# Graph kernel on Trainium2: head outputs beside the next set's transposes, scores on their own, scores kept negated

## The chip, the cores and the metric

The kernel runs on the 8 cores of one Trainium2 chip. Each core takes 8 of the 64 graphs with a copy of all weights, and no core waits for another. The metric is the device time of the slowest core in microseconds; the kernel before takes 455.14 us in the median of three runs (453.97 to 456.85).

## The reference, cut to what matters

Six layers run over `x` (64 graphs of 128 nodes with 384 features): three directed graph convolutions, two bilinear ones, and one attention layer, which is the part that the change touches. Ahead of each block stands a layer norm with a maximum against zero; after it the residual is added.

```python
q = _split_heads(input_graph @ Wq + bq)      # 12 heads of 32
k = _split_heads(input_graph @ Wk + bk)
v = _split_heads(input_graph @ Wv + bv)
scores = einsum('bhqd,bhkd->bhqk', q, k) / sqrt(32)
scores = scores + beta * adj_e
scores = where(adj_e > 0, scores, -9000000000000000.0)
probs = softmax(scores, axis=-1)
out = einsum('bhqk,bhkd->bhqd', probs, v)
```

## The kernel before, in words

A core works on its 8 graphs in two halves of 4 graphs (`HALVES`, `GROUP`). Everything is float32; the dense products are made of three matmuls on rounded high and low parts (`product`, lines 109 to 111). Five engines run hand-written streams in parallel and meet at semaphores: TensorE (PE) does matmuls and transposes into eight PSUM banks, VectorE (DVE), ScalarE (ACT) and GpSimd (POOL) take them out, SyncE (SP) issues all DMAs.

Layers 0 to 4 run half by half up to about 349 us of the span. The attention layer is the rest. It has 16 units, `v` = 0 to 15: two sets of heads for each of 8 graphs (`SETS` = 2, `UNITS` = 16), six heads to a unit. A unit goes through these steps, and the letters are used below:

- **S**, `head_score` (L547): six score matmuls, each with 32 rows of contraction (one head) and 128 columns, written to the two banks of `head_bank` that belong to the set. A float32 matmul of this kind is two instructions in the trace, so S is 12 rows. `begin_scores` waits until VectorE has read the scores of unit `v - 2` (`heads_ready`).
- `take_head_scores` on VectorE (L1109): six `tensor_tensor_reduce` add `edge_bias` (beta times the adjacency, or the mask value), write `scores` and reduce each row to its maximum. After each three of them a `tensor_scalar` (L1116) turns the maximum's sign, since the exponential wants the negative maximum as its bias; only then `heads_ready` is raised.
- `head_exponent` on ScalarE (L782): six exponentials in place, three for each of the two tiles of the set.
- **T**, `transpose_prob` (L560): six transposes of 128 x 128, three to each bank of `probsT_bank`. `take_probsT` copies the first bank out on ScalarE (L772), the second on VectorE (L1121).
- **O**, `output` (L575): six products of the transposed probabilities with 33 columns of values (32 and a column of ones that gives the row sum), 12 rows in the trace. They go into one bank, O{g}, for both sets of a graph.
- `finish` on VectorE (L1128, L1130, L1136), once for a graph: reciprocal of the sums, product, residual. The second of them raises `head_out_ready`, which frees the bank; the third raises `y_ready`, which lets SyncE store the graph.

S of unit `v + 2` is issued right after T of unit `v`. `OUTPUTS_IN` says with which unit which outputs go: before, both sets of a graph go with the even unit two after the graph's first; the first set stands between the transposes of that unit, the second between the scores of that unit. `FILLS_AFTER` puts the remaining projections behind even units: **M** (two of the six query and key mixes of the second half, 18 matmuls of 512 columns) behind units 0, 2 and 4, **V** (a value projection, 9 matmuls of 384 columns) behind units 6, 8, 10 and 12.

Fills and O banks share a ring of two banks (`RING`, `ring_bank`): an item may start when the item two places ahead of it has been taken out (`ring_free`, `leaves`). The ring's order is O0, M2, M3, O1, M4, M5, O2, V0, O3, V1, and for the second half O0, V2, O1, V3, O2, O3.

```python
for v in range(UNITS):
    outputs = OUTPUTS_IN.get(v, [])
    beside_transposes, beside_scores = outputs[:-1], outputs[-1:]
```

## Time and profile before

| | us |
|---|---|
| median of three runs, slowest core | 455.14 (453.97 to 456.85) |
| span of the profiled execution, core 6, the slowest | 453.0 |
| spans of the other cores in that execution | 450.3 to 452.8 |
| PE busy | 415.9 (92% of the span) |
| DVE busy | 328.2 (72%) |
| ACT busy | 161.8 (36%) |
| from the first S (350.8) to the end | 102.2 |

The profile is of one execution. A span runs from a core's first to its last instruction; the execution itself also has what lies around the span, and the page gives no separate time for it, so the span is set against the median of the runs, from which it differs by 2.1 us. The granted clock is 1.00 at TensorE's full 2.4 GHz and 0.50 at 1.2 GHz. A matmul's listed duration includes draining, so the pace of a stream is read from the distance between the starts of rows.

### The profile page before, as it was taken

The page shows a single profiled execution, that of the slowest core. Times are in us where ns is not written, and L with a number is a line of the kernel's source. Part 1 is how long each engine was busy: PE and PEld are TensorE (multiplying, and loading weights), DVE is VectorE, ACT ScalarE, POOL GpSimd, SP SyncE. Part 2 cuts the span into 40 slices and gives each one's busy share as a digit, 9 for nine tenths or more (in the row PEclk, how much of TensorE's full clock was granted, in tenths as well). Part 3 has the DMA queues.
Part 4 walks back from the last instruction along what each step waited for, and adds up shares of the span by engine and source line. Part 5 has one row for each costly group of instructions (what it writes and reads, how often), then busy time and mean ns, then how long its engine had stood idle before and what let it go on. Part 6 is the DMA issues. An engine that isn't in the chain of part 4 may idle for free.

```text
span 453.0 us, 6563 instructions; the slowest of 8 cores (450.3 to 453.0 us)
## 1 busy us (share of the span) xinstructions
PE 415.9 (92%) x2264; PEld 365.1 (81%) x2264; DVE 328.2 (72%) x1005; ACT 161.8 (36%) x367; POOL 134.5 (30%) x176
## 2 busy tenths in 40 slices
PE   5999949979989999689999979999599999999996
PEld 4998948968978989668887958978578788888886
DVE  3887797798797786898587977659988634453544
ACT  2344214242110142305344333144063755343442
POOL 1216655643721115924610621002602500000000
PEclk9699969979989999979999989999889998886867
DMA  7997022000040000040000040000000000000000
GB/s 214 266 291 157 2 69 90 0 1 0 1 158 0 1 1 1 0 158 1 0 2 2 0 157 1 0 1 0 2 0 0 1 2 17 20 17 20 17 19 35
DMA packets 9040, 19.55 MB, mean 43 GB/s; under 512 B 1584, under 2 KB 5808, under 8 KB 8880
## 3 DMA queue, kind: packets, MB, share of 16 engines
q1 hardware_dynamic: 9008, 19.14, 14.4%
q8 instruction: 18, 0.29, 0.3%
q14 instruction: 14, 0.11, 0.1%
HBM read 17.57 MB, written 1.57 MB: 42 GB/s over the span
## 4 chain that ended last, share of the span: by engine, by line
PE 79%; DVE 15%; ACT 2%; DMA 2%; issue 1%; SPq 0%; DVEq 0%
PE bank L109 17%; PE bank L110 16%; PE bank L111 16%; PE bank L547 5%; DVE features L852 5%; PE bank L575 5%; PE bank L375 3%; PE bank L376 3%; PE bank L319 3%; PE bank L560 3%; PE bank L347 2%; PE bank L471 2%; DMA raw_weights<-in_weights 2%; DVE row_max L870 1%; PE bank L366 1%; DVE u L1013 1%
## 5 line engine op out<-in xcount | busy, mean ns | idle before, releaser
L109 PE MATMUL bank<-weights_high,hT 128*128 128x384 f32 x288 | 110.4, 383 | 9.4 <-DVE value L1000 5.1
L110 PE MATMUL bank<-weights_low,hT 128*128 128x384 f32 x288 | 103.9, 361 | 0.0
L111 PE MATMUL bank<-weights_high,hT 128*128 128x384 f32 x288 | 103.6, 360 | 0.0
L109 PEld LDWEIGHTS bank<-weights_high,hT 128*128 128x128 f32 x288 | 60.3, 209 | 12.1 <-DVE value L1000 5.4
L110 PEld LDWEIGHTS bank<-weights_low,hT 128*128 128x128 f32 x288 | 60.4, 210 | 1.7
L111 PEld LDWEIGHTS bank<-weights_high,hT 128*128 128x128 f32 x288 | 59.7, 207 | 0.0
L859 DVE TENSOR_TENSOR proj<-bank,directed_bias 128x384 f32<-128x384 f32 x72 | 38.5, 552 | 17.2 <-PE bank L111 17.2
L109 PE MATMUL bank<-hT,weights_high 128*128 128x512 f32 x108 | 45.4, 420 | 0.0
L1215 POOL TENSOR_TENSOR weights_low<-raw_weights,weights_high 128x1152 fp32r<-128x1152 f32 x15 | 42.5, 2864 | 8.2 <-ACT weights_high L634 8.2
L645 ACT ACTIVATE hT<-bank 128x384 fp32r<-128x384 f32 x48 | 21.5, 487 | 63.5 <-PE bank L319 63.5
L782 ACT ACTIVATE scores<-scores,head_max 128x128 f32<-128x128 f32 x96 | 30.0, 390 | 37.6 <-DVE head_max L1116 37.6
L1109 DVE CUSTOM_DVE_ANT_0 scores<-bank,edge_bias 128x128 f32<-128x128 f32 x96 | 22.7, 286 | 28.5 <-issue 23.8
L111 PE MATMUL bank<-hT,weights_low 128*128 128x512 f32 x108 | 43.1, 399 | 0.0
L110 PE MATMUL bank<-hT,weights_high 128*128 128x512 f32 x108 | 43.1, 399 | 0.0
L852 DVE SCALAR_TENSOR_TENSOR features<-h,features 128x384 f32<-128x384 f32 x24 | 34.7, 1489 | 0.0
L1231 POOL TENSOR_TENSOR inv<-var,minus_half 128x1 f32<-128x1 f32 x24 | 15.6, 649 | 61.4 <-DVE var L917 61.4
L844 DVE SCALAR_TENSOR_TENSOR hT<-bank,hT 128x384 fp32r<-128x384 f32 x48 | 24.8, 552 | 11.7 <-ACT hT L645 11.7
L575 PE MATMUL bank<-head_value,probsT 128*128 128x33 f32 x192 | 33.0, 274 | 0.0
L575 PEld LDWEIGHTS bank<-head_value,probsT 128*128 128x128 f32 x192 | 29.1, 209 | 4.7 <-issue 0.6
L640 ACT ACTIVATE h<-features,pre_shift,pre_rstd 128x384 f32<-128x384 f32 x28 | 17.6, 697 | 38.6 <-DVE pre_shift L839 38.6
L1208 POOL TENSOR_TENSOR pre_rstd<-pre_var,minus_half 128x2 f32<-128x2 f32 x16 | 12.2, 765 | 56.9 <-DVE pre_var L834 56.9
L1272 POOL TENSOR_TENSOR std<-var,half_const 128x2 f32<-128x2 f32 x8 | 6.1, 767 | 76.1 <-DVE var L1042 76.1
(123 smaller groups left out, 799.6 us busy)
## 6 DMA issues: line engine op xcount, KB each, us to landing
raw_weights<-in_weights SPq DMA_DIRECT2D x18, 576.0 KB, 7.3
out<-features SPq DMA_DIRECT2D x8, 192.0 KB, 1.9
directed_bias<-in_directed_bias SPq DMA_DIRECT2D x1, 1152.0 KB, 13.4
features<-in_x SPq DMA_DIRECT2D x4, 192.0 KB, 5.3
features<-in_x SPq DMA_DIRECT2D x1, 768.0 KB, 13.2
directed_bias<-in_directed_bias SPq DMA_DIRECT2D x1, 576.0 KB, 12.2
directed_gamma<-in_directed_gamma SPq DMA_DIRECT2D x1, 576.0 KB, 15.0
directed_beta<-in_directed_beta SPq DMA_DIRECT2D x1, 576.0 KB, 10.5
```

Of the source, the lines that this page charges most:

```text
L109: pe.matmul(out, left[0], right[0], start=start, stop=False)
L110: pe.matmul(out, left[0], right[1], start=False, stop=False)
L111: return pe.matmul(out, left[1], right[0], start=False, stop=stop)
L547: last = pe.matmul(head_bank[j][:, c * NODES:(c + 1) * NODES], qkT[rows, n, 0, c, g, :], qkT[rows, n, 1, c, g, :], start=True, stop=True)
L575: last = pe.matmul(ring_of(n, f"O{g}")[:, k * WIDE:(k + 1) * WIDE], probsT[:, g % 2, k % ROW_TILES, k // ROW_TILES, :], head_value[:, n, g ...
L645: act.activation(hT[:, t % HALVES, :, 0, g, :], hT_bank_of(t, g)[:, 0:FEATS].rearrange("p (c n) -> p c n", c=CHUNKS), ACT.Relu).then_inc(h ...
L782: last = act.activation(scores[:, g % 2, k, :], scores[:, g % 2, k, :], ACT.Exp, bias=head_max[:, g % 2, k // ROW_TILES, j:j + 1])
L844: dve.scalar_tensor_tensor(hT[:, t % HALVES, :, 1, g, :], hT_bank_of(t, g)[:, 0:FEATS].rearrange("p (c n) -> p c n", c=CHUNKS), 0.0, hT[:, ...
L852: dve.scalar_tensor_tensor(at, h[:, t % HALVES, g, :], 0.0, at, ALU.max, ALU.add).then_inc(x_updated, 1)
L859: dve.tensor_tensor(proj[:, g, m, :], w_bank[m][:, 0:FEATS], d_bias[:, t // HALVES, m, :], ALU.add)\
L1109: last = dve.tensor_tensor_reduce(scores[:, g % 2, c * ROW_TILES + j, :], head_bank[j][:, c * NODES:(c + 1) * NODES], edge_bias[:, graph(n ...
L1215: pool.tensor_tensor(low[:, at], raw[:, at], high[:, at].bitcast(F32), ALU.subtract).then_inc(split_done, 1)
```

## The change

Two things change. First the order of TensorE's instructions in the attention layer: every unit from 1 to 15 now takes the outputs of the unit just before it, all between its transposes, and its scores run without anything between them. The last unit's outputs still stand alone at the end. Second, the sign of the scores: the query projection is scaled by the negative factor with a negative bias, `edge_bias` is built negated, VectorE reduces with the minimum, which is then already the negative of the row maximum, and ScalarE's exponential reads the scores with `scale=-1.0`. The two sign turns a unit (L1116) and their waits fall away. One `tensor_scalar` of 128 x 1 (`minus_edge`) is added early in the kernel, at the start of the second layer.

The streams of ScalarE, GpSimd and SyncE keep their instructions in the same order, and so does the ring.

```diff
-OUTPUTS_IN = {2 * (n * GROUP + g) + 2: [(n, g, s) for s in range(SETS)] for n in range(HALVES) for g in range(GROUP)}
-
-OUTPUTS_IN |= {UNITS - 1 + s: [(HALVES - 1, GROUP - 1, s)] for s in range(SETS)}
+OUTPUTS_IN = {(n * GROUP + g) * SETS + s + 1: (n, g, s) for n in range(HALVES) for g in range(GROUP) for s in range(SETS)}
...
                 for v in range(UNITS):
-                    outputs = OUTPUTS_IN.get(v, [])
-                    beside_transposes, beside_scores = outputs[:-1], outputs[-1:]
-                    for heads in beside_transposes:
-                        begin_outputs(*heads)
+                    if v:
+                        begin_outputs(*OUTPUTS_IN[v])
                     for i in range(of_unit):
                         transpose_prob(v, i)
-                        for heads in beside_transposes:
-                            output(*heads, i)
-                    for heads in beside_scores:
-                        begin_outputs(*heads)
+                        if v:
+                            output(*OUTPUTS_IN[v], i)
                     if v + SETS < UNITS:
                         begin_scores(v + SETS)
-                    for i in range(of_unit):
-                        if v + SETS < UNITS:
+                        for i in range(of_unit):
                             head_score(v + SETS, i)
-                        for heads in beside_scores:
-                            output(*heads, i)
                     for item in FILLS_AFTER.get(v, ()):
                         fill(*item)
...
-                               ACT.Identity, bias=(qk_bias[:, 1, c:c + 1] if m else q_bias_scaled[:, c:c + 1]),
-                               scale=(1.0 if m else HEAD_SCALE)).then_inc(qk_ready, 1)
+                               ACT.Identity, bias=(qk_bias[:, 1, c:c + 1] if m else minus_q_bias[:, c:c + 1]),
+                               scale=(1.0 if m else -HEAD_SCALE)).then_inc(qk_ready, 1)
...
                         last = act.activation(scores[:, g % 2, k, :], scores[:, g % 2, k, :], ACT.Exp,
-                                              bias=head_max[:, g % 2, k // ROW_TILES, j:j + 1])
+                                              bias=minus_max[:, g % 2, k // ROW_TILES, j:j + 1], scale=-1.0)
...
                     for c in range(ROWS):
                         last = dve.tensor_tensor_reduce(scores[:, g % 2, c * ROW_TILES + j, :],
                                                         head_bank[j][:, c * NODES:(c + 1) * NODES],
-                                                        edge_bias[:, graph(n, g), :], 1.0, LOWEST, ALU.add, ALU.max,
-                                                        head_max[:, g % 2, c, j:j + 1])
-                    last.then_inc(head_max_done, 1)
-                    of_tile = head_max[:, g % 2, :, j]
-                    dve.wait_ge(head_max_done, v * TILES + part + 1)
-                    dve.tensor_scalar(of_tile, of_tile, -1.0, None, ALU.mult).then_inc(heads_ready, 1)
+                                                        edge_bias[:, graph(n, g), :], 1.0, HIGHEST, ALU.add, ALU.min,
+                                                        minus_max[:, g % 2, c, j:j + 1])
+                    last.then_inc(heads_ready, 1)
...
-                    for n, g, s in OUTPUTS_IN.get(v, []):
-                        if s == SETS - 1:
-                            finish(n, g)
+                    if v and OUTPUTS_IN[v][2] == SETS - 1:
+                        finish(*OUTPUTS_IN[v][0:2])
                 finish(1, GROUP - 1)
...
-                    dve.tensor_scalar(q_bias_scaled[:, :], qk_bias[:, 0, :], HEAD_SCALE, None, ALU.mult).then_inc(q_bias_ready, 1)
+                    dve.tensor_scalar(minus_q_bias[:, :], qk_bias[:, 0, :], -HEAD_SCALE, None, ALU.mult).then_inc(q_bias_ready, 1)
+                    dve.tensor_scalar(minus_edge[:, :], edge[:, :], -1.0, None, ALU.mult).then_inc(minus_edge_ready, 1)
```

Place 1, TensorE in units 1 and 2, before. L560 is T, L547 is S, L575 is O; the first piece is S of unit 1's place and the start of T of unit 2, the second the start of the scores issued behind T of unit 2.

```order
1545 L547 MATMUL bank<-qkT 128x128 [waits heads_ready,qk_ready]
1546 L547 MATMUL bank<-qkT 128x128 x5
1547 L560 MATMUL bank<-ident,scores 128x128 [waits pT_ready_dve,pT_ready_act,head_exp_done,qk_ready,head_value_ready]
1548 L575 MATMUL bank<-head_value,probsT 128x33
...
1557 L547 MATMUL bank<-qkT 128x128 [waits qk_ready,heads_ready,pT_ready_dve,pT_ready_act]
1558 L575 MATMUL bank<-head_value,probsT 128x33
1559 L547 MATMUL bank<-qkT 128x128
1560 L575 MATMUL bank<-head_value,probsT 128x33
```

The same place after; L558 is T, L545 is S, L573 is O there.

```order
1539 L558 MATMUL bank<-ident,scores 128x128 [waits pT_ready_dve,pT_ready_act,head_exp_done,qk_ready,head_value_ready]
1540 L573 MATMUL bank<-head_value,probsT 128x33
...
1551 L545 MATMUL bank<-qkT 128x128 [waits heads_ready,qk_ready]
1552 L545 MATMUL bank<-qkT 128x128 x5
1553 L558 MATMUL bank<-ident,scores 128x128 [waits pT_ready_act,head_exp_done,pT_ready_dve]
1554 L573 MATMUL bank<-head_value,probsT 128x33
...
1565 L545 MATMUL bank<-qkT 128x128 [waits heads_ready,qk_ready]
1566 L545 MATMUL bank<-qkT 128x128 x5
```

The outputs have moved out of unit 2's scores; unit 1, which had none before, has one set between its transposes, unit 2 the other. The first output now waits for the probabilities of the unit just before it.

Place 2, VectorE, one unit without `finish`, before:

```order
638 L1121 COPY probsT<-bank 128x384 [waits pT_in_psum]
639 L1109 ISA scores,head_max<-bank,edge_bias 128x128 [waits edge_bias_ready,heads_in_psum]
640 L1109 ISA head_max 128x1
...
644 L1109 ISA head_max 128x1
645 L1116 TENSOR_SCALAR head_max<-head_max 128x3 [waits head_max_done]
646 L1109 ISA scores,head_max<-bank,edge_bias 128x128
...
652 L1116 TENSOR_SCALAR head_max<-head_max 128x3 [waits head_max_done]
653 L1121 COPY probsT<-bank 128x384 [waits pT_in_psum]
```

The same place after; L1100 is the reduction and L1109 the copy there.

```order
633 L1109 COPY probsT<-bank 128x384 [waits pT_in_psum]
634 L1100 ISA scores,minus_max<-bank,edge_bias 128x128 [waits edge_bias_ready,heads_in_psum]
635 L1100 ISA minus_max 128x1
...
644 L1100 ISA scores,minus_max<-bank,edge_bias 128x128
645 L1100 ISA minus_max 128x1
646 L1109 COPY probsT<-bank 128x384 [waits pT_in_psum]
```

The six reductions are the same in number and shape, and the two sign turns with their waits are gone.

## Rows read from the trace of the kernel before

**Rows 1.** The profile page: the span, and TensorE's line of the busy times

```profile
span 453.0 us, 6563 instructions; the slowest of 8 cores (450.3 to 453.0 us)
PE 415.9 (92%) x2264; PEld 365.1 (81%) x2264; DVE 328.2 (72%) x1005; ACT 161.8 (36%) x367; POOL 134.5 (30%) x176
```

**Rows 2.** Busy time by stretch from T of one odd unit to the next

```profile
365.61:379.23 13.62, 13.62 (x79) 11.22 (x78) 5.63 (x33) 5.85 (x16) 0.00 (x0) 0.87 0.05 16
379.23:392.89 13.66, 13.66 (x79) 11.25 (x78) 5.63 (x33) 5.85 (x16) 0.00 (x0) 0.88 0.04 15
392.89:403.95 11.06, 11.06 (x71) 9.74 (x70) 5.63 (x33) 5.16 (x15) 0.00 (x0) 0.85 0.01 1
403.95:415.64 11.69, 11.69 (x70) 10.14 (x69) 5.63 (x33) 4.97 (x15) 0.00 (x0) 0.79 0.05 19
415.64:427.44 11.80, 11.80 (x70) 10.28 (x69) 5.54 (x33) 5.08 (x15) 0.00 (x0) 0.79 0.05 17
427.44:439.15 11.71, 11.71 (x70) 10.23 (x69) 5.72 (x34) 5.04 (x15) 0.00 (x0) 0.79 0.05 18
439.15:445.33 6.18, 5.92 (x49) 5.36 (x48) 2.92 (x17) 3.22 (x9) 0.00 (x0) 0.82 0.09 32
```

**Rows 3.** Timeline of TensorE: start, length, line, shape

```profile
360.52 0.94 PE L547 MATMUL bank<-qkT 32*128 32x128 f32 x12
361.39 0.50 PE L109 MATMUL bank<-hT,weights_high 128*128 128x512 f32 x1
...
367.22 0.33 PE L560 MATMUL bank<-ident,scores 128*128 128x128 f32 x1
367.39 0.31 PE L575 MATMUL bank<-head_value,probsT 128*128 128x33 f32 x2
...
369.05 0.48 PE L547 MATMUL bank<-qkT 32*128 32x128 f32 x2
...
373.70 0.77 PE L109 MATMUL bank<-hT,weights_high 128*128 128x512 f32 x1
```

**Rows 4.** Timeline of TensorE: a value projection at full clock, and what follows it

```profile
357.77 0.44 PE L109 MATMUL bank<-weights_high,hT 128*128 128x384 f32 x1
...
359.44 0.49 PE L319 MATMUL bank<-ident,h 128*128 128x128 f32 x3
```

**Rows 5.** TensorE alone by stretch: length, busy, granted clock, DMA share, GB/s

```profile
367.22:369.05 1.83, 1.83 (x20) 1.00 0.01 4
...
412.61:415.64 3.03, 3.03 (x10) 0.50 0.03 8
...
448.30:449.20 0.90, 0.90 (x5) 0.50 0.00 0
```

**Rows 6.** Timeline of VectorE in units 1 and 2

```profile
367.48 0.29 DVE L1109 CUSTOM_DVE_ANT_0 scores<-bank,edge_bias 128x128 f32<-128x128 f32 x1 [0.46 <-PE bank L547]
367.69 0.08 DVE L1109 DVE_READ_ACCUMULATOR2_ANT head_max<- 128x1 f32 x1
...
373.50 0.29 DVE L1109 CUSTOM_DVE_ANT_0 scores<-bank,edge_bias 128x128 f32<-128x128 f32 x1 [3.81 <-issue]
...
375.16 0.23 DVE L1128 RECIPROCAL inv_sum<-bank 128x12 f32<-128x12 f32 x1
375.42 0.56 DVE L1130 TENSOR_TENSOR h<-bank,inv_sum 128x384 f32<-128x384 f32 x1
```

**Rows 7.** Timeline of ScalarE: the exponentials of unit 3

```profile
368.44 1.86 ACT L782 ACTIVATE scores<-scores,head_max 128x128 f32<-128x128 f32 x6 [1.56 <-DVE head_max L1116]
```

**Rows 8.** Timeline of TensorE in units 14 and 15

```profile
441.82 0.33 PE L560 MATMUL bank<-ident,scores 128*128 128x128 f32 x1
...
445.33 0.88 PE L560 MATMUL bank<-ident,scores 128*128 128x128 f32 x6 [0.26 <-ACT probsT L772]
446.04 3.16 PE L575 MATMUL bank<-head_value,probsT 128*128 128x33 f32 x24
```

**Rows 9.** Timeline of VectorE: the last graph's finish

```profile
449.24 0.23 DVE L1128 RECIPROCAL inv_sum<-bank 128x12 f32<-128x12 f32 x1 [2.17 <-PE bank L575]
```

More of the change, by code:

```diff
@@ L54 @@
 MASKED = -9000000000000000.0
-LOWEST = -3.4028234663852886e38
+LOWEST, HIGHEST = -3.4028234663852886e38, 3.4028234663852886e38
 FIRST_FILLS = [(0, what) for what in ("T0", "T1", "T2", "T3", "M0", "M1", "M2", "M3", "M4", "M5")]
@@ L65 @@
 FILLS_AFTER |= {MIXES + 2 * g: [(1, f"V{g}")] for g in range(GROUP)}
-OUTPUTS_IN = {2 * (n * GROUP + g) + 2: [(n, g, s) for s in range(SETS)] for n in range(HALVES) for g in range(GROUP)}
-OUTPUTS_IN |= {UNITS - 1 + s: [(HALVES - 1, GROUP - 1, s)] for s in range(SETS)}
+OUTPUTS_IN = {(n * GROUP + g) * SETS + s + 1: (n, g, s) for n in range(HALVES) for g in range(GROUP) for s in range(SETS)}
 RING = FIRST_FILLS + FILLS_BEFORE
 for unit_nth in range(UNITS + 1):
-    RING += [(n, f"O{g}") for n, g, s in OUTPUTS_IN.get(unit_nth, []) if s == 0]
+    RING += [(n, f"O{g}") for n, g, s in (OUTPUTS_IN[unit_nth],) if s == 0] if unit_nth else []
     RING += FILLS_AFTER.get(unit_nth, [])
@@ L148, in build @@
         v_bias, qk_bias = sb("v_bias", [P, FEATS]), sb("qk_bias", [P, 2, CHUNKS])
-        q_bias_scaled, edge = sb("q_bias_scaled", [P, CHUNKS]), sb("edge", [P, 1])
+        minus_q_bias, edge, minus_edge = sb("minus_q_bias", [P, CHUNKS]), sb("edge", [P, 1]), sb("minus_edge", [P, 1])
         head_value = sb("head_value", [P, HALVES, GROUP, HEADS, WIDE])
@@ L225, in build @@
             sem("q_bias_ready"), sem("ones_ready"), sem("masked_part_done"), sem("edge_bias_ready"), sem("bias_added"))
+        minus_edge_ready = sem("minus_edge_ready")
         qk_in_psum, qk_ready, head_value_in_psum, head_value_ready = (
             sem("qk_in_psum"), sem("qk_ready"), sem("head_value_in_psum"), sem("head_value_ready"))
-        heads_in_psum, head_max_done, heads_ready, head_exp_done = (
-            sem("heads_in_psum"), sem("head_max_done"), sem("heads_ready"), sem("head_exp_done"))
+        heads_in_psum, heads_ready, head_exp_done = sem("heads_in_psum"), sem("heads_ready"), sem("head_exp_done")
         pT_in_psum, pT_ready_act, pT_ready_dve = sem("pT_in_psum"), sem("pT_ready_act"), sem("pT_ready_dve")
@@ L582, in attention @@
                 for v in range(UNITS):
-                    outputs = OUTPUTS_IN.get(v, [])
-                    beside_transposes, beside_scores = outputs[:-1], outputs[-1:]
-                    for heads in beside_transposes:
-                        begin_outputs(*heads)
+                    if v:
+                        begin_outputs(*OUTPUTS_IN[v])
                     for i in range(of_unit):
                         transpose_prob(v, i)
-                        for heads in beside_transposes:
-                            output(*heads, i)
-                    for heads in beside_scores:
-                        begin_outputs(*heads)
+                        if v:
+                            output(*OUTPUTS_IN[v], i)
                     if v + SETS < UNITS:
                         begin_scores(v + SETS)
-                    for i in range(of_unit):
-                        if v + SETS < UNITS:
+                        for i in range(of_unit):
                             head_score(v + SETS, i)
-                        for heads in beside_scores:
-                            output(*heads, i)
                     for item in FILLS_AFTER.get(v, ()):
                         fill(*item)
-                for heads in OUTPUTS_IN[UNITS]:
-                    begin_outputs(*heads)
-                    for i in range(of_unit):
-                        output(*heads, i)
+                begin_outputs(*OUTPUTS_IN[UNITS])
+                for i in range(of_unit):
+                    output(*OUTPUTS_IN[UNITS], i)
             pe.wait_ge(built, 7)
@@ L1096, in make_edge_bias @@
             def make_edge_bias():
-                dve.tensor_scalar(edge_bias[:, :, :], adj_t[:, :, :], 0.0, MASKED, ALU.is_le, ALU.mult)\
+                dve.tensor_scalar(edge_bias[:, :, :], adj_t[:, :, :], 0.0, -MASKED, ALU.is_le, ALU.mult)\
                    .then_inc(masked_part_done, 1)
                 dve.wait_ge(masked_part_done, 1)
-                dve.scalar_tensor_tensor(edge_bias[:, :, :], adj_t[:, :, :], edge[:, 0:1], edge_bias[:, :, :],
+                dve.wait_ge(minus_edge_ready, 1)
+                dve.scalar_tensor_tensor(edge_bias[:, :, :], adj_t[:, :, :], minus_edge[:, 0:1], edge_bias[:, :, :],
                                          ALU.mult, ALU.add).then_inc(edge_bias_ready, 1)
```

2 lines of the change are left out of this document (1 added, 1 removed).

## Prediction

> **What bounds the kernel now.** I read the page first: TensorE is busy for 415.9 of 453.0 us [rows 1], so the span can only fall where TensorE's own work gets shorter or its waits go. Then I cut the attention layer into stretches that each run from T of one odd unit to T of the next [rows 2]. In the six full stretches (13.62, 13.66, 11.06, 11.69, 11.80 and 11.71 us) TensorE is busy all the time, while VectorE works 5.5 to 5.7 us and ScalarE 5.0 to 5.9 us. So there TensorE is the path, and the others have about half of the time free. The third thing to see is the granted clock: 0.87, 0.88, 0.85, then 0.79 three times. TensorE loses its clock in a stretch in which it never rests.
>
> The timeline says what that work consists of [rows 3]. S alone, 12 rows, goes from 360.52 to 361.39: 0.87 us. The pair of M goes from 361.39 to 365.61: 4.22 us. T and S of unit 1 take 365.61 [rows 2] to 367.22, 1.61 us. T with O between the transposes takes 367.22 to 369.05: 1.83 us. S with O between the scores takes 369.05 to 373.70: 4.65 us, for six scores and six outputs, 0.775 us a couple. Yet a score alone is 0.87 / 6 = 0.145 us, and an output alone is two rows of 3.16 / 24 = 0.13 us, 0.26 us [rows 8]. The couple costs 0.37 us more than its parts. Both streams are regular and nothing is waited for, so the loss comes with every change between a score, on 32 rows of the array, and an output, on 128. The pair of M behind it takes from 373.70 to 379.23, 5.53 us instead of 4.22, part of it at half clock. A V takes 1.67 us at full clock [rows 4] and 3.03 us at 0.50 [rows 5].
>
> **The change part by part: the order.** I cost one pair of units, then each stretch.
>
> Before, a pair without its fill is 1.61 + 1.83 + 4.65 = 8.09 us. After, it is twice T with O and S alone: 2 x (1.83 + 0.87) = 5.40 us. That is 2.69 us less for the same instructions: twelve changes between the array's two shapes inside the mixed part become one change in and one out per S, and these lie already within the 0.87 and 1.83.
>
> The fills come back to full clock if the thin part no longer loses it: a pair of M 4.22 us, a V 1.67 us. I take that, since T, S and T with O, which is all the new order has between fills, stand ahead of each mixed part before and the clock falls only well into that mixed part.
>
> New waits. The outputs of a graph now end with T of the even unit, S and the fill follow at once, and `finish`, which frees the O bank, still stands behind that unit's reductions on VectorE. From the end of S: 0.26 us until VectorE starts (367.22 to 367.48), six reductions at 0.21 us each (367.48 to 367.69) or 1.26 us, the reciprocal 0.26 us and the product 0.56 us [rows 6], and an estimated 0.15 us for the handovers: 2.5 us. Who needs that bank? In the ring, the second M of units 2 and 4, which could start 4.22 / 2 = 2.11 us after S: it waits 0.39 us. Behind a V it is the next unit's O: O2 (first half) for unit 7, O3 for unit 9, O0 for unit 11, O1 for unit 13, the one named being that whose `finish` must be through. T of these units could start 1.67 us after S and starts at 2.5: it waits 0.83 us, and all of TensorE behind it. Before, these banks had a unit more time. The last one, O3 of the second half in unit 15, follows V3 in the ring and is free.
>
> Other waits that the new order tightens: T with O of a unit needs both copies of the unit just before. VectorE's copy takes about as long as a 384-column product, 0.56 us, and S gives it 0.87 us of cover; if the cover went, each unit would pay the difference. The exponentials of a unit start 368.44 - 367.22 = 1.22 us after S and take 1.86 us [rows 6, 7]; the T that needs them comes after a fill, one T with O and one S, at least 1.67 + 1.83 + 0.87 = 4.37 us later, so about 1.2 us of slack. I cost both at nothing.
>
> So a stretch with M is 5.40 + 4.22 + 0.39 = 10.01 us, and one with V 5.40 + 1.67 + 0.83 = 7.90 us. Against the stretches [rows 2]:
> with M: 13.62 - 10.01 = 3.61 and 13.66 - 10.01 = 3.65, together 7.26 us.
> With V: 3.16, 3.79, 3.90 and 3.81, together 14.66 us.
>
> The end. From T of 13 to T of 15 it is 6.18 us [rows 2], 439.15 to 441.82 for T and S and 3.51 us from there to 445.33, in which TensorE has hardly work left and T of 15 waits for ScalarE, whose exponentials of unit 15 wait for VectorE [rows 8]. After: 1.83 + 0.87 + 3.51, less 0.20 for one sign turn, 6.01 us: 0.17 less. From T of 15 to the last reciprocal it is 449.24 - 445.33 = 3.91 us [rows 8, 9]. After: T with O 1.83, then VectorE's copy, which nothing covers now, 0.56, then 12 rows of O at 0.13, 1.58: 3.97 us, 0.06 more. TensorE is half idle there and may be at half clock; five rows of O in 0.90 us at 0.50 [rows 5], 0.18 us each, would add 0.6, and I take half of it, 0.3. What follows the reciprocal, 3.76 us to the end of the span, stays.
>
> **The sign.** Reductions before: heads of unit 4 start at 373.50, the reciprocal behind the two sign turns at 375.16, 1.66 us, of which six reductions are 1.26 [rows 6]; two turns are 0.40 us of VectorE, 0.20 each. In the full stretches VectorE has over 5 us free, so it counts only where VectorE is waited for, and there it is in the sums above. In units 0 and 1 TensorE waits little; between 0 and 0.4 us may be gained, and I take none. The minimum in place of the maximum is not in this trace. The same form of instruction as a maximum is 0.21 us; between 0.21 and the 0.56 of a 384-column product, I take 0.21. A scale of -1 in the exponential replaces a scale of 1, none. `minus_edge` is one small operation: between 0 and 0.56 us, I take 0.2, as for the reciprocal's 0.23.
>
> **The sum.** 7.26 + 14.66 + 0.17 - 0.06 - 0.3 - 0.2 = 21.5 us. The span falls from 453.0 to 431.5 us. The median of the runs stands 2.1 us above the profiled span, so the time is 455.1 - 21.5 = 433.6 us.
>
> **The rivals.** (A) The clock still falls. For it: it falls in busy but thin work, and the new order is thin for 5.4 us, with a wait of 0.83 us added. Against it: T with O ran at 1.00 in the row shown [rows 5], and each mixed part was entered at full clock. If it falls once in each of six stretches, a fill costs again 3.03 - 1.67 = 1.36 us or 5.53 - 4.22 = 1.31 us, six times 1.34 is 8 us, and T or S at half clock some more: 442 us.
> The Trainium skill, "TensorE: Matmul & The Clock Gate", section "HAM oscillation — how this bites in real kernels", lays such losses to pauses in which the engine has nothing to do. The trace goes further, since the clock fell in stretches with no pause [rows 2]. By the page alone only the new short waits could bring a fall, and the time stays 433.6; by the row thin work can do it too, and then A's 442 holds.
>
> (B) The handovers become the bound. T of every unit now hangs on the unit just before, on both copying engines, and ScalarE takes its copy behind the exponentials in its queue. For it: my 2.5 us chain shows that a wait of this kind decides four stretches already. Against it: the slack of 1.2 us. If the chain is 1 us longer than I have it, six stretches give back 6 us: 439.6 us.
>
> (C) Slower than before: the clock falls in the thin part and the fills no longer bring it back. Place: units 1 to 13. With O at 0.18 instead of 0.13 a row, T with O grows by that ratio to 2.5 us, S at most to 1.74, a pair to 8.5; M doubles at most to 8.4 and V is 3.03. A stretch with M is 16.9 us, 3.3 more than before, one with V 11.5, about as before: 6.5 us slower, 461.6 us. It decides only if all fills run at half clock. Against it: before, a full-clock row follows every half-clock fill, as shares of 0.79 to 0.88 show. A minimum that takes over 0.44 us would make VectorE the bound (12 x 0.44 + 2.6 = 7.9 us a stretch), but the sign of a comparison is a small thing to cost that.
>
> **How the numbers follow.** My forecast 0.76; A, wholly or in some stretches, 0.14; B 0.08; C 0.01; the minimum 0.01. A change of under about 1%, 4.5 us, is what a measurement of this kernel can hardly tell from none. The forecast, A and B all lie over 1% below before: faster 0.98, within 1% 0.01, slower 0.01. The range: if the new waits do not show (4 x 0.83 + 2 x 0.39 = 4.1 us), the sum is 429.5, which I hold unlikely, so the low end is 430.0. The high end is 441.0, which takes in B and most of A.
>
> **What would show it.** In the changed profile T with O should take 1.83 us and S 0.87 us in every unit; stretches from T of one odd unit to the next should be 10.0 and 7.9 us, at a granted clock of 1.00; TensorE should stand idle for 0.8 us ahead of T in units 7, 9, 11 and 13, released by VectorE's product in `finish`, and 0.4 us within M in units 2 and 4. No row of the sign turn is left and reductions are 0.21 us apart. The forecast is wrong if fills after unit 2 run at 0.50, if T waits for ScalarE's copy or exponentials before unit 15, or if the stretches before the attention layer move by more than 1 us.

## The result and the profile after

The changed kernel takes 433.86 us in the median (432.26 to 434.56), against 455.27 us for the kernel before in the same comparison: a ratio of 0.9532 with a 95% interval of 0.9513 to 0.955. The profiled execution has a span of 432.8 us on core 3; the other cores lie between 428.2 and 431.5 us. The forecast was 433.6 us.

The page's first lines after, which answer to [rows 1]:

```profile
span 432.8 us, 6533 instructions; the slowest of 8 cores (428.2 to 432.8 us)
...
PE 390.0 (90%) x2264; PEld 344.2 (80%) x2264; DVE 323.2 (75%) x974; ACT 161.5 (37%) x367; POOL 134.7 (31%) x176
```

TensorE issues as many matmuls as before and is busy 25.9 us less. Busy time by stretch, from T of one odd unit to T of the next, which answers to [rows 2]; the last two rows are T of unit 15 to the last reciprocal, and from there to the end. Columns are the stretch, its length, busy time of PE, PEld, DVE, ACT and POOL with instruction counts, the granted clock, the DMA share and GB/s:

```profile
366.29:376.22 9.93, 9.89 (x79) 8.38 (x78) 5.09 (x29) 5.85 (x16) 0.00 (x0) 1.00 0.06 22
376.22:386.14 9.92, 9.88 (x79) 8.38 (x78) 5.08 (x29) 5.85 (x16) 0.00 (x0) 1.00 0.06 21
386.14:393.94 7.80, 7.19 (x71) 6.57 (x70) 4.53 (x28) 4.84 (x14) 0.00 (x0) 1.00 0.01 2
393.94:401.76 7.82, 7.21 (x70) 6.59 (x71) 5.09 (x29) 4.96 (x16) 0.00 (x0) 1.00 0.07 25
401.76:409.57 7.81, 7.20 (x69) 6.59 (x70) 5.09 (x29) 4.96 (x16) 0.00 (x0) 1.00 0.09 28
409.57:417.40 7.83, 7.22 (x69) 6.61 (x70) 5.09 (x29) 4.97 (x16) 0.00 (x0) 1.00 0.08 27
417.40:423.57 6.17, 4.57 (x48) 4.33 (x49) 4.03 (x18) 3.53 (x11) 0.00 (x0) 1.00 0.09 32
423.57:429.05 5.48, 4.97 (x30) 4.73 (x30) 0.81 (x2) 0.49 (x1) 0.00 (x0) 0.62 0.10 36
```

The two stretches with M fell from 13.62 and 13.66 to 9.93 and 9.92 us, the four with V from 11.06, 11.69, 11.80 and 11.71 to 7.8 us each, and the clock is 1.00 in all six. Together they are 22.4 us shorter. One thing got longer: T of 15 to the last reciprocal was 3.91 us [rows 8, 9] and is 5.48 us, at a clock of 0.62. From the first S (351.54) to the last reciprocal (429.05) the slowest core takes 77.5 us, and before it was 98.4; the other cores are within 0.2 us of it in both. This length is used below beside the time, since the time also carries the start of that S, which differs from core to core, by 2.7 us before and by 4.5 us after.

The timeline of TensorE after shows the new unit and the wait. L558 is T, L573 O, L545 S:

```profile
368.94 0.33 PE L558 MATMUL bank<-ident,scores 128*128 128x128 f32 x1
369.10 0.31 PE L573 MATMUL bank<-head_value,probsT 128*128 128x33 f32 x2
...
370.77 0.94 PE L545 MATMUL bank<-qkT 32*128 32x128 f32 x12
371.64 0.50 PE L107 MATMUL bank<-hT,weights_high 128*128 128x512 f32 x1
...
391.49 0.45 PE L107 MATMUL bank<-weights_high,hT 128*128 128x384 f32 x1
...
393.94 0.30 PE L558 MATMUL bank<-ident,scores 128*128 128x128 f32 x1 [0.61 <-issue]
```

T with O takes 1.83 us and S 0.87 us, as before [rows 3]. V starts at 391.49 and T of unit 7 at 393.94, 2.45 us later, of which V is 1.67: a wait of 0.78 us. The profile puts it down to "issue", naming no releaser. Who it was is seen on VectorE, around that wait:

```profile
391.74 0.29 DVE L1100 CUSTOM_DVE_ANT_0 scores<-bank,edge_bias 128x128 f32<-128x128 f32 x1 [0.60 <-PE bank L545]
...
391.96 0.29 DVE L1100 CUSTOM_DVE_ANT_0 scores<-bank,edge_bias 128x128 f32<-128x128 f32 x1
...
393.01 0.23 DVE L1116 RECIPROCAL inv_sum<-bank 128x12 f32<-128x12 f32 x1
393.28 0.56 DVE L1118 TENSOR_TENSOR h<-bank,inv_sum 128x384 f32<-128x384 f32 x1
393.94 0.56 DVE L1124 TENSOR_TENSOR features<-h,features 128x384 f32<-128x384 f32 x1
```

The product of `finish` ends just ahead of 393.94, and T with O starts with VectorE's next instruction. The runs below test that reading. The minimum is no dearer than the maximum: reductions start 0.21 to 0.22 us apart (391.74, 391.96), as before [rows 6].

### The profile page after: what moved, and what is told of

Read it like the earlier page. It is cut to its first block, busy times and chain, and to the rows that moved or that the text cites. A ratio compares the mean times of both kernels' runs of the same rounds, so it can differ in the third digit from the quotient of the medians.

```text
span 432.8 us, 6533 instructions; the slowest of 8 cores (428.2 to 432.8 us)
## 1 busy us (share of the span) xinstructions
PE 390.0 (90%) x2264; PEld 344.2 (80%) x2264; DVE 323.2 (75%) x974; ACT 161.5 (37%) x367; POOL 134.7 (31%) x176
## 4 chain that ended last, share of the span: by engine, by line
PE 76%; DVE 15%; ACT 4%; DMA 2%; issue 2%; SPq 0%; DVEq 0%
PE bank L107 17%; PE bank L108 16%; PE bank L109 16%; DVE features L842 5%; PE bank L373 4%; PE bank L374 4%; PE bank L573 3%; PE bank L558 3%; PE bank L317 3%; PE bank L545 3%; DMA raw_weights<-in_weights 2%; PE bank L345 2%; PE bank L469 2%; DVE row_max L860 1%; PE bank L364 1%
## 5 line engine op out<-in xcount | busy, mean ns | idle before, releaser
L107 PE MATMUL bank<-weights_high,hT 128*128 128x384 f32 x288 | 107.2, 372 | 10.8 <-DVE value L990 5.0
L108 PE MATMUL bank<-weights_low,hT 128*128 128x384 f32 x288 | 101.3, 352 | 0.0
L109 PE MATMUL bank<-weights_high,hT 128*128 128x384 f32 x288 | 101.3, 352 | 0.0
L107 PEld LDWEIGHTS bank<-weights_high,hT 128*128 128x128 f32 x288 | 58.1, 202 | 14.8 <-DVE value L990 5.3
L108 PEld LDWEIGHTS bank<-weights_low,hT 128*128 128x128 f32 x288 | 58.0, 201 | 1.7
L109 PEld LDWEIGHTS bank<-weights_high,hT 128*128 128x128 f32 x288 | 57.7, 200 | 0.0
L107 PE MATMUL bank<-hT,weights_high 128*128 128x512 f32 x108 | 44.4, 411 | 0.1
L109 PE MATMUL bank<-hT,weights_low 128*128 128x512 f32 x108 | 42.1, 390 | 0.0
L108 PE MATMUL bank<-hT,weights_high 128*128 128x512 f32 x108 | 42.1, 390 | 0.0
L772 ACT ACTIVATE scores<-scores,minus_max 128x128 f32<-128x128 f32 x96 | 30.0, 390 | 19.4 <-DVE minus_max L1100 19.4
L558 PE MATMUL bank<-ident,scores 128*128 128x128 f32 x96 | 27.1, 307 | 4.0 <-issue 2.4
L573 PEld LDWEIGHTS bank<-head_value,probsT 128*128 128x128 f32 x192 | 29.5, 218 | 0.8 <-issue 0.6
L1196 POOL TENSOR_TENSOR pre_rstd<-pre_var,minus_half 128x2 f32<-128x2 f32 x16 | 11.2, 697 | 59.3 <-DVE pre_var L824 59.3
L573 PE MATMUL bank<-head_value,probsT 128*128 128x33 f32 x192 | 29.1, 248 | 0.5 <-DVE probsT L1109 0.5
```

The source lines that it names most:

```text
L107: pe.matmul(out, left[0], right[0], start=start, stop=False)
L108: pe.matmul(out, left[0], right[1], start=False, stop=False)
L109: return pe.matmul(out, left[1], right[0], start=False, stop=stop)
L558: last = pe.transpose(probsT_bank[bank][:, c * NODES:(c + 1) * NODES], scores[:, g % 2, c * ROW_TILES + tiles[bank], :], ident[:, :])
L573: last = pe.matmul(ring_of(n, f"O{g}")[:, k * WIDE:(k + 1) * WIDE], probsT[:, g % 2, k % ROW_TILES, k // ROW_TILES, :], head_value[:, n, g ...
L772: last = act.activation(scores[:, g % 2, k, :], scores[:, g % 2, k, :], ACT.Exp, bias=minus_max[:, g % 2, k // ROW_TILES, j:j + 1], scale= ...
```

## The experiments

Each ratio below is against the kernel before, run in the same comparison; in brackets stands its 95% interval.

**What does the order bring, and what the sign?** `order_only` is the changed kernel with the maximum, its two sign turns a unit and the positive scale. `sign_only` is the kernel before with the sign part.

```diff
 # order_only, against the changed kernel
-                                                        edge_bias[:, graph(n, g), :], 1.0, HIGHEST, ALU.add, ALU.min,
+                                                        edge_bias[:, graph(n, g), :], 1.0, LOWEST, ALU.add, ALU.max,
                                                         minus_max[:, g % 2, c, j:j + 1])
-                    last.then_inc(heads_ready, 1)
+                    last.then_inc(head_max_done, 1)
+                    of_tile = minus_max[:, g % 2, :, j]
+                    dve.wait_ge(head_max_done, v * TILES + part + 1)
+                    dve.tensor_scalar(of_tile, of_tile, -1.0, None, ALU.mult).then_inc(heads_ready, 1)
```

> The new order alone; the sign turns of the maximum stay. If the order brings the gain, T with O takes 1.83 us and S 0.87 us as in the changed kernel, the fills run at clock 1.00, and each wait behind finish is 0.4 us longer than in the changed kernel (two sign turns of 0.20 us): four stretches with V and two with M, 2.4 us, and 0.2 us at the end, so about 2.6 us above the changed kernel, 436.5 us. Rival: if taking the turns off VectorE carries a good part of the gain, it stays above 440 us.

> The sign part alone, in the old order. My theory: VectorE has 5 us free in every stretch, so only the end (0.2 us) and the start of the layer (0 to 0.4 us) move: 454.5 to 455.3 us, no change that can be measured. Rival: TensorE's mixed part is paced by VectorE's reads of the scores, then 32 turns of 0.20 us show, 6 us less.

`order_only` has the ratio 0.9632 (0.9592 to 0.9672), median 439.63 us. `sign_only` has 1.0017 (0.9994 to 1.004), which is no change. So the order carries the gain, and the sign part is worth nothing in the old order but about a per cent of the old time in the new one, 4.5 us, where I had expected 2.6; `order_only` is 3 us above the 436.5 that I had expected. In `order_only` the granted clock fell in the middle of the layer on three cores (0, 4 and 7). Two cores of the same execution, first core 4 and then core 2:

```profile
393.00:401.00 8.00, 7.07 (x56) 0.71 0.07 25
401.00:409.00 8.00, 8.00 (x55) 0.65 0.08 28
```

```profile
393.00:401.00 8.00, 7.00 (x69) 1.00 0.06 21
401.00:409.00 8.00, 7.00 (x70) 1.00 0.07 25
```

On core 4, T of unit 7 waited 1.00 us by the profile, against 0.61 in the changed kernel:

```profile
393.94 0.30 PE L559 MATMUL bank<-ident,scores 128*128 128x128 f32 x1 [1.00 <-issue]
...
401.70 0.69 PE L107 MATMUL bank<-weights_high,hT 128*128 128x384 f32 x1
...
404.75 0.41 PE L559 MATMUL bank<-ident,scores 128*128 128x128 f32 x1
```

V, from 401.70 to 404.75, is at half clock there, 3.05 us. From the first row of the first S to the last row of the last S the eight cores took, from their timelines:

```
kernel             0     1     2     3     4     5     6     7
before           90.8  90.9  90.9  90.8  90.9  90.8  90.8  90.8
changed          68.4  68.3  68.4  68.4  68.4  68.4  68.4  68.4
order_only       74.1  71.0  70.7  71.1  74.2  70.7  71.1  74.2
```

70.7 against 68.4 is 2.3 us, the longer waits that I had in the expectation; 74.2 against 70.7 is 3.5 us of clock, on three of eight cores. The time is that of the slowest core, so it decides. Three more cores (1, 3 and 6) lost the clock later, around their last S, and took 2.3 us longer than cores 2 and 5 from there to the last reciprocal. All eight have the same waits; why they part is not shown.

**Where does the old order lose its time?** Both kernels here are the kernel before; only the mixed part of even units is regrouped.

```diff
 # scores_then_outputs (threes: the same in groups of three scores, three outputs)
-                    for i in range(of_unit):
-                        if v + SETS < UNITS:
-                            head_score(v + SETS, i)
-                        for heads in beside_scores:
-                            output(*heads, i)
+                    if v + SETS < UNITS:
+                        for i in range(of_unit):
+                            head_score(v + SETS, i)
+                    for i in range(of_unit):
+                        for heads in beside_scores:
+                            output(*heads, i)
```

> The old order, but in even units the six scores run first and the six outputs behind them, instead of in turns. My theory (each change between 32 and 128 rows of the array costs 0.18 us, and the thin mixed part loses the clock): that part falls from 4.65 to 0.87 + 1.56 = 2.4 us, six times 2.2 us, 13 us; if the clock holds too, another 8 us: 434 us, as fast as the changed kernel although no output has moved to another unit. Rival 1, outputs are costly wherever they are not beside transposes: the part stays at 4 us or more and the time above 450 us. Rival 2, the clock still falls in it: about 442 us.

> The old order, but scores and outputs of even units alternate in groups of three: four changes of shape instead of twelve. If a change costs 0.18 us, the part is 2.43 + 4 x 0.18 = 3.2 us instead of 4.65, six times 1.5 us is 9 us, so 446 us with the clock as before and 438 us if the clock holds. Rival, the loss is one of issuing single instructions and not of changes: half-way between 12 and 2 changes shows no such proportion, the part stays over 4 us.

`scores_then_outputs` has 0.9398 (0.935 to 0.9445), median 428.69 us: without moving one output to another unit and with the sign turns still in, it is faster than the changed kernel, and 5 us below what I had expected. `threes` has 0.9541 (0.9502 to 0.9581), median 435.48 us. Its mixed part takes 2.75 us, where the rival, the issuing of single instructions, wanted over 4. The mixed part on TensorE's timeline, first with the scores ahead of the outputs, then in threes:

```profile
368.19 0.94 PE L547 MATMUL bank<-qkT 32*128 32x128 f32 x12
369.06 1.53 PE L575 MATMUL bank<-head_value,probsT 128*128 128x33 f32 x12
370.42 0.48 PE L109 MATMUL bank<-hT,weights_high 128*128 128x512 f32 x1
```

```profile
367.66 0.71 PE L547 MATMUL bank<-qkT 32*128 32x128 f32 x6
368.29 0.86 PE L575 MATMUL bank<-head_value,probsT 128*128 128x33 f32 x6
369.08 0.71 PE L547 MATMUL bank<-qkT 32*128 32x128 f32 x6
369.72 0.86 PE L575 MATMUL bank<-head_value,probsT 128*128 128x33 f32 x6
370.41 0.48 PE L109 MATMUL bank<-hT,weights_high 128*128 128x512 f32 x1
```

The part is 2.23 us with 2 changes of shape, 2.75 us with 4, and 4.65 us with 12 [rows 3]. That is (2.75 - 2.23) / 2 = 0.26 us and (4.65 - 2.75) / 8 = 0.24 us for one change: the price goes about by the number of changes. The 0.24 holds a little of the clock, since the last couple of the 4.65 us takes 0.88 us where the others take 0.75 to 0.76 on the timeline of the kernel before; without that it is 0.22. Taking turns is not dear in itself: T and O, both on 128 rows, take 1.83 us in turns [rows 3] and more one after the other, as `transposes_then_outputs` below shows. O alone is 1.36 us for 12 rows, 0.113 us a row. `scores_then_outputs` kept the clock at 1.00 on all eight cores; in `threes` it fell on the slowest core in three of the four stretches with V (0.83, 0.89, 0.90), and in the second of these TensorE was busy for all of its 8.72 us. The last stretch with V, T of 13 to T of 15, and T of 15 to the last reciprocal in `scores_then_outputs`, TensorE alone:

```profile
406.55:413.89 7.34, 7.34 (x70) 1.00 0.09 29
413.89:419.01 5.12, 4.86 (x49) 1.00 0.11 38
419.01:422.52 3.51, 3.48 (x30) 1.00 0.15 56
```

This says where it beats the changed kernel, 72.6 against 77.5 us from the first S to the last reciprocal. Its six stretches take 49.1 us instead of 51.1: they are busy throughout, while those of the changed kernel hold the waits for `finish`. The other 3.0 us are the end, 5.12 + 3.51 = 8.63 us instead of 6.17 + 5.48 = 11.65, where 24 rows of O are left behind T of 15 and the first 12 need nothing of unit 15, so that TensorE has work during the last copies. That this backlog is the reason is read from the rows; no run takes it alone.

**Is finish what TensorE waits for?** The changed kernel with two instructions of VectorE moved:

```diff
 # finish_first
                     take_probsT(v)
+                    done = OUTPUTS_IN[v][0:2] if v and OUTPUTS_IN[v][2] == SETS - 1 else None
+                    if done:
+                        finish(*done)          # reciprocal and product
                     if v + SETS < UNITS:
                         take_head_scores(v + SETS)
-                    if v and OUTPUTS_IN[v][2] == SETS - 1:
-                        finish(*OUTPUTS_IN[v][0:2])
+                    if done:
+                        add_head_out(*done)    # the residual
```

> The changed kernel, with one thing moved: VectorE does finish's reciprocal and product (which free the O bank) ahead of the next scores' reductions, and only the residual behind them. My theory (finish behind the reductions is what TensorE waits for ahead of T in units 7, 9, 11, 13 and inside M): stretches fall from 7.81 to 5.40 + 1.67 = 7.07 us and from 9.93 to 9.62 us, 4 x 0.74 + 2 x 0.31 = 3.6 us: ratio to before 0.945. Rival: the wait is for ScalarE (its copy stands behind the exponentials), then moving VectorE's work changes nothing, 0.953, or costs since the reductions start 0.3 us later.

`finish_first` has 0.9436 (0.9421 to 0.9451), median 429.34 us. The waits are gone, in one stretch with M and two with V:

```profile
364.89:374.50 9.61, 9.61 (x79) 1.00 0.07 23
391.12:398.13 7.01, 7.01 (x70) 1.00 0.09 30
398.13:405.15 7.02, 7.02 (x71) 1.00 0.08 29
```

From the first to the last S all cores take 64.5 us, 3.9 less than the changed kernel. That settles the wait: `finish` behind the reductions held the bank.

**The value of standing between the transposes.** The changed kernel, with O behind T:

```diff
 # transposes_then_outputs
                     for i in range(of_unit):
                         transpose_prob(v, i)
-                        if v:
+                    if v:
+                        for i in range(of_unit):
                             output(*OUTPUTS_IN[v], i)
```

> The changed kernel, but outputs run behind the six transposes instead of between them. T alone is 0.75 us, O alone 1.36 us, together 2.11 instead of 1.83: 0.28 us in each of 15 units, 4.2 us, ratio 0.963 if standing between the transposes is worth that. If outputs alone are thin enough for the clock to fall with the waits, 6 us more, 0.975. Rival: the waits behind finish take up the difference and the ratio stays at 0.953.

`transposes_then_outputs` has 0.9683 (0.9665 to 0.97), median 440.8 us, between my two figures. Timeline of core 2 in units 1 and 2:

```profile
364.67 0.82 PE L558 MATMUL bank<-ident,scores 128*128 128x128 f32 x6
365.32 1.43 PE L573 MATMUL bank<-head_value,probsT 128*128 128x33 f32 x12
366.67 0.94 PE L545 MATMUL bank<-qkT 32*128 32x128 f32 x12
367.54 0.87 PE L558 MATMUL bank<-ident,scores 128*128 128x128 f32 x6
368.25 1.42 PE L573 MATMUL bank<-head_value,probsT 128*128 128x33 f32 x12
369.61 0.94 PE L545 MATMUL bank<-qkT 32*128 32x128 f32 x12
```

T and O of unit 2 take 2.07 us instead of 1.83. Two cores took 71.4 us from the first to the last S, 3.0 more than the changed kernel, five took 75.3 to 75.4 and one 79.2, so the clock fell on six of eight. On the slowest core, of 10.8 us lost there, the order costs 3.0 and the clock 7.8.

**The end.** Four kernels on top of `finish_first` change what surrounds T of unit 15.

```diff
 # both: ScalarE copies unit 14's probabilities ahead of unit 15's exponentials
                 for v in range(UNITS):
-                    take_probsT(v)
+                    if v != UNITS - 2:
+                        take_probsT(v)
+                    if v == UNITS - 3:
+                        take_probsT(v + 1)
 # late_backlog: both, and the last outputs later
+BESIDE_TRANSPOSES = {v: OUTPUTS_IN[v] for v in range(1, UNITS - 3)} | {UNITS - 2: OUTPUTS_IN[UNITS - 3]}
 # value_late: finish_first, V3 behind unit 13, outputs of unit 14 behind T of 15
+FILLS_AFTER |= {MIXES + 2 * g + (g == GROUP - 1): [(1, f"V{g}")] for g in range(GROUP)}
 # keep_clock: finish_first, and ahead of T of 15 three products that nobody reads
+                        for _ in range(3):
+                            pe.matmul(head_bank[0][:, :], ident[:, :],
+                                      edge_bias[:, 0:GROUP, :].rearrange("p g n -> p (g n)"), start=True, stop=True)
```

> finish_first, and ScalarE copies the probabilities of unit 14 ahead of the exponentials of unit 15. T of unit 15 then waits for three exponentials instead of six and a copy: it starts 1.1 us earlier; if the clock then holds longer at the end, another 0.5 to 1 us. Together with finish_first's 3.6 us: 4.7 to 5.7 us below the changed kernel, ratio 0.941 to 0.943. Rival: the end is set by VectorE's copies and finish, then it is as finish_first.

`both` has 0.9428 (0.9413 to 0.9443), median 429.18 us: by the time not to be told from `finish_first`. From T of 13 to T of 15 the profiled core took 5.36 instead of 6.14 us, where I had expected 1.1 us less: T of 15 now waits for VectorE's copy. From there to the last reciprocal it took 5.14 instead of 5.25 us, still in part at half clock. So the chain is 0.9 us shorter, on every core (72.5 to 72.7 us from the first S to the last reciprocal, against 73.4 to 73.5), and the time does not show it because the first S came 1.2 us later in the mean of the eight cores (349.75 against 348.58), ahead of anything that was changed.

> both, and the last outputs held back: T of unit 13 stands alone (so S of unit 15 is 1.1 us earlier), its outputs go beside T of 14, those of unit 13 behind it, those of unit 14 behind T of 15. My theory (the changed kernel has nothing left for TensorE in the chain of unit 15 and loses the clock there, 5.48 us from T of 15 to the last reciprocal against 3.51 with outputs held back): 2 to 3 us less than both, ratio 0.935 to 0.938. Rival: the chain after the last scores is the same, so only 1.1 us is gained.

`late_backlog` has 0.9462 (0.9445 to 0.9479), median 430.72 us: slower than `both`, against my expectation. Two cores of the same execution, T of unit 15 and the last 24 rows of O, first on core 0 and then on core 3:

```profile
417.58 0.85 PE L559 MATMUL bank<-ident,scores 128*128 128x128 f32 x6
418.27 1.43 PE L574 MATMUL bank<-head_value,probsT 128*128 128x33 f32 x12
419.89 2.45 PE L574 MATMUL bank<-head_value,probsT 128*128 128x33 f32 x12 [0.20 <-DVE probsT L1119]
```

```profile
418.55 1.52 PE L559 MATMUL bank<-ident,scores 128*128 128x128 f32 x6
419.87 5.17 PE L574 MATMUL bank<-head_value,probsT 128*128 128x33 f32 x24
```

Core 3 is at half clock already in T. Six cores took 8.7 us from the last S to the last reciprocal, two 11.0 us, and the two set the time. Even the six are only 0.4 us shorter from the first S to the last reciprocal than in `both`, where I had expected 2 to 3.

> finish_first with three added products (identity by 512 columns of edge_bias, into a score bank that nobody reads any more) ahead of T of unit 15, in the 1.6 us in which TensorE waits. They compute nothing that is used. If the clock at the end falls for lack of dense work, T and the last 12 rows of O run at 1.00: those rows take 1.4 us instead of 2.74 and the run is 1.3 us shorter than finish_first (0.941). Rival: the clock falls anyway, or the products are not through in time and delay T: 0.944 to 0.946.

`keep_clock` has 0.9447 (0.9432 to 0.9461), median 429.73 us, which is the rival's range and not my 0.941. The clock held on all eight cores:

```profile
417.67 2.82 PE L584 MATMUL bank<-edge_bias,ident 128*128 128x512 f32 x6
420.33 0.27 PE L558 MATMUL bank<-ident,scores 128*128 128x128 f32 x1
...
422.77 1.50 PE L573 MATMUL bank<-head_value,probsT 128*128 128x33 f32 x12 [0.60 <-DVE probsT L1114]
```

The last 12 rows take 1.50 us instead of 2.74: the clock's price in them is 1.2 us, as expected. But the six added rows fill 2.66 us where 1.6 were free, and T of 15 comes 0.9 us later. The cores end 0.4 us sooner after their last S (8.6 instead of 9.0 us), too little to show in the ratio.

> finish_first, and the last value projection V3 stands behind unit 13's scores instead of unit 12's, with the outputs of unit 14 behind T of 15 instead of beside it. My theory (the end is slow since TensorE has no dense work left there: it idles 1.6 us, then runs its last outputs at clock 0.50): V fills the wait for the exponentials of unit 15 and holds the clock; from T of 11 to the last reciprocal about 15.8 us instead of 18.4, ratio 0.938. Rival: the end is set by the chain VectorE, ScalarE, transposes, copies, so V there only delays it: 0.944 or more.

`value_late` has 0.9501 (0.9481 to 0.9521), median 432.02 us, and is slower. The stretch that gave up its V is thin for 5.4 us and T of 13 now waits itself. Core 7:

```profile
410.12 0.30 PE L558 MATMUL bank<-ident,scores 128*128 128x128 f32 x1 [0.72 <-ACT probsT L764]
...
411.92 1.36 PE L545 MATMUL bank<-qkT 32*128 32x128 f32 x12
413.21 0.69 PE L107 MATMUL bank<-weights_high,hT 128*128 128x384 f32 x1
```

S takes 1.29 us and V runs at half clock: the fill holds the clock in the end and loses it one stretch earlier. The cores part here too: from the first S to the last reciprocal six took 73.1 us, core 3 71.6 and core 6, which sets the time, 75.7.

**Two combinations.** `scores_outputs_negated` is `scores_then_outputs` with the sign part. `dense_late` is `late_backlog` with five added products on rounded weights, cheaper than those of `keep_clock`; like them they compute nothing that is used.

```diff
 # dense_late
+            def dense(count):
+                pe.wait_ge(heads_ready, (UNITS - 1) * TILES)
+                for _ in range(count):
+                    pe.matmul(head_bank[0][:, :], w_of(FIRST_A)[0][:, 0, 0, 0:P], hT_group(FIRST_A + 1, 0)[0], start=True, stop=True)
...
+                    if v == UNITS - 2:
+                        dense(3)
+                    if v == UNITS - 1:
+                        dense(2)
```

> scores_then_outputs with the sign part as well. That order has no wait behind finish, so the sign can only shorten the chain at the end by 0.2 us and the start by 0 to 0.4 us: ratio 0.939, the same as without it. Rival: as in the new order, where the sign part was worth more than its own time through the clock, it gains 1 us or more, 0.937 or less.

`scores_outputs_negated` has 0.9426 (0.9404 to 0.9448), median 428.5 us: the sign part adds nothing that can be told from 0.9398 (0.935 to 0.9445), as expected. From the first S to the last reciprocal it brings 0.2 us: 72.4 instead of 72.6.

> late_backlog, with five added products of 512 columns that compute nothing used: three in the wait ahead of T of unit 14 (0.6 us), two ahead of T of unit 15. In late_backlog six cores took 8.7 us from the last score to the last reciprocal at a clock that fell near the end, and two took 11.0 us at 0.50. If the clock is what set them apart, no core falls now, all eight take about 7.6 us and the ratio is 0.938 to 0.940, below every kernel so far. Rival: the slow cores are slow for another reason; then two or more of them stay at 10 us or more and the ratio is 0.944 or above.

`dense_late` has 0.9405 (0.938 to 0.9431), median 427.64 us, with all eight cores at 1.00 to the last reciprocal and 8.0 to 8.1 us from the last S to it, where I had expected about 7.6; no core stands apart. The end on core 1:

```profile
418.44 2.77 PE L574 MATMUL bank<-head_value,probsT 128*128 128x33 f32 x24
```

The 24 rows take 2.77 us, which were 5.17 on core 3 of `late_backlog`. So the two slow cores of `late_backlog` were a matter of the clock. The intervals of the last two kernels, of `scores_then_outputs`, `finish_first` and `both` overlap: by the time none of them is shown to be the fastest, and each beats the changed kernel. The length from the first S to the last reciprocal does tell them apart, since it agrees within 0.4 us between the cores of each: 71.5 us in `dense_late`, 72.4 in `scores_outputs_negated`, 72.6 in `scores_then_outputs` and `both`, 73.1 in `keep_clock`, 73.5 in `finish_first`, 77.5 in the changed kernel. It is from one execution of each.

## Why the prediction was right, and where its steps were off

**The cost of mixing scores and outputs: right in the sum, off in its parts.** I had 0.37 us lost in a couple, two changes, 0.18 us each. The runs show 0.22 to 0.26 us. I had priced a row of O at 0.13 us from the last 24 rows before, some of which ran at half clock; O alone is 0.113 us. Since both errors sit in the same 4.65 us, the sum did not move. That this mixing, and not the place of the outputs, was the old order's loss is shown by `scores_then_outputs`. That a change of rows is what costs, as I had argued, fits all three counts; no run changed the rows alone.

**The stretches: right.** 10.01 us forecast and 9.93 and 9.92 measured with M, 7.90 and 7.80 to 7.83 with V.

**The new waits: right in place, size and cause.** 0.83 us forecast ahead of T in units 7, 9, 11 and 13, 0.78 measured; 0.39 in M, 0.36 measured as 4.58 - 4.22 (371.64 to 376.22). `finish_first` removed them.

**The clock: right for the changed kernel, with less margin than its chance said.** It held at 1.00 through all six stretches. Rival A did not happen, but `order_only` is 0.4 us of waiting away and shows it in the middle of the layer on three cores of eight, and `threes`, `transposes_then_outputs` and `value_late` show it too. In all of these TensorE is busy most of the time. The Trainium skill, "TensorE: Matmul & The Clock Gate", section "HAM oscillation — how this bites in real kernels", explains such losses by pauses. The traces show them without a pause as well, before [rows 2] and in `threes`, and they show that with thin work a longer wait goes with a fall: none of eight cores lost the clock ahead of the end with waits of 0.61 us, six did with waits of 1.00.

**The sign: the step that failed.** I wrote that it counts only where VectorE is waited for, and priced it at its own 0.20 us a turn. With that the waits agree (2.3 us between `order_only` and the changed kernel on cores that kept the clock). What it left out is the clock, which with the turns back in fell on six cores, at 2.3 to 3.5 us each; the measured worth is 4.5 us. The waits longer by 0.4 us are all that the turns change for TensorE, so they are the likely cause, though cores with the same waits also kept the clock.

**The end: mis-sized.** From T of 15 to the last reciprocal I had 3.97 + 0.3 = 4.27 us; it is 5.48. The 0.3 was for half of the last outputs at half clock. TensorE waits 1.6 us ahead of T of 15, and on every core the last 12 rows then run at 0.50, 2.74 us instead of 1.4. `keep_clock` prices this at 1.2 us. From T of 13 to T of 15 I had 6.01 us, and it is 6.17.

**The number: nearer than its terms, in part by luck.** The end is 1.4 us longer than forecast. The six stretches were forecast 21.92 us shorter and are 22.4, 0.5 us better. The first S of the slowest core came 0.7 us later than before (351.54 against 350.82) where I had 0.2 for the added operation; that is a matter of which core is slowest, as the mean of the eight cores did not move (349.15 before, 349.05 after). Together the span is 432.8 us, 1.3 above the forecast 431.5. To this I added 2.1 us for the median above the profiled span, and here it is 433.86 - 432.8 = 1.1 us, as the profiled execution (434.56 us) was the slowest of the four. That gave back 1.0 us, and so the time came within 0.3 us of 433.6.

## What to carry to other kernels

Count the changes between matmuls on 32 rows of the array and matmuls on all 128, since here each costs about 0.25 us; six small products of one kind followed by six of the other cost half of what they cost in turns. Test the smallest regrouping first: leaving every output in its unit and only sorting the mixed part was faster than the change. When an order is made tighter, look for the buffer whose release now stands behind unrelated work on another engine: moving its two instructions forward gave 1% more. And judge a wait of TensorE in thin work by what it does to the clock as well, on all cores, because the slowest one is the time.

## What the runs showed of the hardware that I had not expected

A change between matmuls on 32 and on 128 rows cost 0.22 to 0.26 us here, more than the 0.145 us of a whole score. Moving one value projection by one unit was enough to lose the clock behind the thin stretch that it left: with V3 moved, S took 1.29 us and V ran at half clock. Cores that execute the same program in the same execution part over this: 70.7 and 74.2 us from the first to the last S in `order_only`, 8.7 and 11.0 us from the last S on in `late_backlog`. Five products of 512 columns, 1.3 us in all on the timeline of `dense_late`, made the eight cores alike again.
